# Masks of a two-layer graph attention kernel: made in the layer-2 stretch, diagonal on VectorE, four adjacency buffers

**Profile.** How to read it: one execution, slowest core, us unless ns; L and a number is a source line. 1 busy time by engine, 2 the same in 40 slices (tenths; PEclk the granted TensorE clock), 3 DMA queues, 4 the chain that set the end, 5 groups by cost and what they waited for, 6 DMA issues and landing times.

```text
span 920.1 us, 24734 instructions
## 1 busy us (share of the span) xinstructions
PE 795.0 (86%) x9409; PEld 727.0 (79%) x9409; DVE 697.7 (76%) x1445; ACT 574.0 (62%) x1809; POOL 236.2 (26%) x327
## 2 busy tenths in 40 slices
PE   1537996999989999899989999899989999999491
PEld 1427885989888988899878988889888988988370
DVE  3469746988787977889777977889687977992471
ACT  1854868686748765686748765686758675653301
POOL 0000300130532225130522226130533225102333
PEclk9959999999999999999999999999999999999786
DMA  6314311533144131622144131633144132301211
GB/s 189 127 46 156 122 59 56 180 113 101 46 150 156 36 110 59 229 89 105 41 151 156 36 110 59 202 115 105 41 150 157 36 110 63 96 16 43 76 47 56
DMA packets 46736, 91.91 MB, mean 100 GB/s; under 512 B 5712, under 2 KB 32016, under 8 KB 45584
## 3 DMA queue, kind: packets, MB, share of 16 engines
q1 hardware_dynamic: 46608, 90.23, 29.7%
HBM read 73.27 MB, written 8.55 MB: 89 GB/s over the span
## 4 chain that ended last, share of the span: by engine, by line
PE 59%; ACT 11%; DVE 9%; issue 9%; DMA 5%; POOL 5%; SPq 1%; POOLq 0%; ACTq 0%; DVEq 0%
PE acc L552 12%; PE acc L553 12%; PE acc L554 12%; PE proj_ps L518 10%; DVE p L898 5%; DMA x_t<-in_x_dram 4%; PE proj_ps L494 4%; PE misc_ps L494 3%; PE htr_ps L502 3%; POOL rstd L841 2%; ACT raw L723 2%; PE xtr_ps L468 2%; POOL rstd L839 1%; ACT z L665 1%; POOL rstd L843 1%
## 5 line engine op out<-in xcount | busy, mean ns | idle before, releaser
L552 PE MATMUL acc<-v,p 128*128 128x129 f16 (+1 forms) x2560 | 508.5, 233 | 19.4 <-DVE p L898 18.4
L553 PE MATMUL acc<-v,p 128*128 128x129 f16 (+1 forms) x2560 | 507.7, 231 | 0.0
L554 PE MATMUL acc<-v,p 128*128 128x129 f16 (+1 forms) x2560 | 507.7, 232 | 0.0
L898 DVE SCALAR_TENSOR_TENSOR p<-G,ug,mask 128x1024 f32<-128x1024 f32 x256 | 326.4, 1278 | 8.1 <-DMA G<-g_rows 8.1
L552 PEld LDWEIGHTS acc<-v,p 128*128 128x128 f16 x2560 | 253.9, 99 | 28.3 <-issue 20.0
L553 PEld LDWEIGHTS acc<-v,p 128*128 128x128 f16 x2560 | 252.8, 99 | 14.9
L554 PEld LDWEIGHTS acc<-v,p 128*128 128x128 f16 x2560 | 251.1, 98 | 7.5
L850 POOL TENSOR_SCALAR_AFFINE_SELECT mask<-mask 128x128 int8<-128x128 int8 x64 | 71.7, 1120 | 351.2 <-DVE mask L891 351.1
L654 ACT ACTIVATE z<-acc,rden 128x128 f32<-128x128 f32 x256 | 91.4, 365 | 69.1 <-DVE rden L911 67.2
L518 PE MATMUL proj_ps<-w,hT 128*128 128x258 f32 x480 | 115.2, 382 | 8.1 <-ACT raw L770 6.7
L518 PEld LDWEIGHTS proj_ps<-w,hT 128*128 128x128 f32 x480 | 86.6, 190 | 21.8 <-ACT raw L770 7.7
(11 more groups left out here) (111 smaller groups left out, 1062.3 us busy)
## 6 DMA issues: line engine op xcount, KB each, us to landing
adj<-in_adj_dram SPq DMA_DIRECT2D x64, 512.0 KB, 4.4
G<-g_rows SPq DMA_DIRECT2D x40, 512.0 KB, 4.4
x_t<-in_x_dram SPq DMA_DIRECT2D x64, 128.0 KB, 4.3
mask<-mask SPq DMA_DIRECT2D x8, 1024.0 KB, 6.4
y<-in_x_dram SPq DMA_DIRECT2D x64, 128.0 KB, 2.4
out_dram<-y SPq DMA_DIRECT2D x64, 128.0 KB, 1.7
hT<-in_L_gnn_W_dram SPq DMA_DIRECT2D x2, 256.0 KB, 3.2
w<-in_L_gnn_W_dram SPq DMA_DIRECT2D x1, 512.0 KB, 7.4
```

Of the source, the lines that this page charges most:

```text
L552: nc.tensor.matmul(dst, p_hi, v_lo, start=(s == 0), stop=False)
L553: nc.tensor.matmul(dst, p_hi, v_hi, start=False, stop=False)
L554: return nc.tensor.matmul(dst, p_lo, v_hi, start=False, stop=(s == T - 1))
L898: nc.vector.scalar_tensor_tensor(out=p[:, (par + u) % 2, s, :], in0=G1[:, u % 2, :], scalar=ug1[:, par, 0, s * H + u:s * H + u + 1], in1=m ...
```

**Timings so far.**

| what | value |
|---|---|
| time, median | 921.66 us |
| profiled execution, its time and its span | 921.86 us, 920.1 us |
| TensorE (PE) busy | 795.0 us (86%) |
| VectorE (DVE) busy | 697.7 us (76%) |
| ScalarE (ACT) busy | 574.0 us (62%) |
| GpSimd (POOL) busy | 236.2 us (26%) |
| diagonal by GpSimd, L850 | 71.7 us, 64 times |
| PE waits for an x tile (`xtr_ps <- DMA x_t`) | 17.0 us in 7 waits, 3.5 us at most |
| DMA of one adjacency tile | 512 KB, median 4.4 us to landing |

**Computes.**

```python
# x: 8 x 1024 x 256 f32, adj: 8 x 1024 x 1024 int32; layer 1: H=4, F=128; layer 2: H=1, F=256
def gat_layer(x, mask, W, a_src, a_dst, bias, concat):
    xl = (x @ W).reshape(B, N, H, F)
    asrc = jnp.einsum('bnhf,hf->bnh', xl, a_src)
    adst = jnp.einsum('bnhf,hf->bnh', xl, a_dst)
    e = leaky_relu(asrc[:, :, None, :] + adst[:, None, :, :], 0.2)
    e = jnp.where(mask[..., None], e, -1e9)
    attn = softmax(e, axis=1)
    out = jnp.einsum('bsdh,bshf->bdhf', attn, xl)
    return (out.reshape(B, N, H * F) if concat else out.mean(axis=2)) + bias

mask = (adj > 0) | jnp.eye(N, dtype=bool)[None]
h = elu(gat_layer(x, mask, W1, att_src1, att_dst1, b1, concat=True))
h = gat_layer(h, mask, W2, att_src2, att_dst2, b2, concat=False)
out = layernorm(x + h)
```

**Modification.** The masks of batch i+1 are made in slots 31 to 38 instead of 9 to 20. The diagonal block is made by VectorE, as the larger of (adj > 0) and an identity tile, so a mask tile takes two or three VectorE instructions and none on GpSimd. Layer 2 reads the mask buffer itself, and the DMA copy is gone. There are four adjacency buffers (`AR = 4`), so four adjacency tiles instead of two are loaded at slot 0.

```diff
-        adj_t = [sb(f"adj{k}", [P, N], I32) for k in range(2)]
+        adj_t = [sb(f"adj{k}", [P, N], I32) for k in range(AR)]
-        mask2 = sb("mask2", [P, T, N], U8)
             def mask_slot(i, s):
-                return s + 1 if first(i, 0) else L_PROJ1[s]
+                return s + 1 if first(i, 0) else S1 - 1 + s
                 def load_adj(b, s, i):
-                    if not first(i, 0) or s >= 2:
-                        hold(sp, mask_compared, b * T + s - 1)
-                    sp.dma_start(adj_t[s % 2][:], adj[b, s * P:(s + 1) * P, :]).then_inc(adj_loaded[s % 2], 16)
+                    if not first(i, 0) or s >= AR:
+                        hold(sp, mask_compared, b * T + s - AR + 1)
+                    sp.dma_start(adj_t[s % AR][:], adj[b, s * P:(s + 1) * P, :]).then_inc(adj_loaded[s % AR], 16)
-                        if l1 and L == S1:
-                            hold(sp, p1_ready, S1 * (i + 1))
-                            if l2:
-                                hold(sp, p2_ready, i * T)
-                            sp.dma_start(mask2[:], mask[:, par, :, :]).then_inc(mask_copied, 16)
                         if nxt and L == 0 and not first(i, 0):
-                            for s in range(2):
+                            for s in range(AR):
                                 load_adj(i + 1, s, i)
                             for n in range(XR):
                                 load_x(i + 1, n, i)
-                        for s in range(2, T):
-                            if nxt and L == mask_slot(i, s - 2):
+                        for s in range(AR, T):
+                            if nxt and L == mask_slot(i, s - AR):
                                 load_adj(i + 1, s, i)
-                def add_own_edges(b, par, s):
...
                 def make_mask(b, par, s):
-                    if s == 0 and not first(b, 2):
-                        dve.wait_ge(mask_copied, 16 * (b - 1))
-                    dve.wait_ge(adj_loaded[s % 2], 16 * (4 * b + s // 2 + 1))
-                    nc.vector.tensor_scalar(mask[:, par, s, :], adj_t[s % 2][:], 0.0, None, ALU.is_gt).then_inc(mask_compared, 1)
+                    if not first(b, 2):
+                        dve.wait_ge(p2_ready, (b - 2) * T + s + 1)
+                    dve.wait_ge(adj_loaded[s % AR], 16 * (T // AR * b + s // AR + 1))
+                    own = slice(s * P, (s + 1) * P)
+                    for cols in (slice(0, s * P), slice((s + 1) * P, N)):
+                        if cols.start < cols.stop:
+                            nc.vector.tensor_scalar(mask[:, par, s, cols], adj_t[s % AR][:, cols], 0.0, None, ALU.is_gt)
+                    nc.vector.scalar_tensor_tensor(out=mask[:, par, s, own], in0=adj_t[s % AR][:, own], scalar=0.0, in1=ident[:],
+                                                   op0=ALU.is_gt, op1=ALU.max).then_inc(mask_compared, 1)
-                                                   in1=mask2[:, s, :], op0=ALU.max, op1=ALU.mult).then_inc(p2_ready, 1)
+                                                   in1=mask[:, 1 - par, s, :], op0=ALU.max, op1=ALU.mult).then_inc(p2_ready, 1)
```

More of the change, by code:

```diff
@@ L30 @@
 XR = 4
+AR = 4
 UNITS = 5
@@ L173, in one_pass @@
             w2_ready = sem("w2_ready")
-            adj_loaded = [sem(f"adj_loaded{k}") for k in range(2)]
+            adj_loaded = [sem(f"adj_loaded{k}") for k in range(AR)]
             x_loaded = [sem(f"x_loaded{k}") for k in range(XR)]
@@ L178, in one_pass @@
             mask_compared = sem("mask_compared")
-            mask_ready = sem("mask_ready")
             p1_ready = sem("p1_ready")
@@ L217, in one_pass @@
             G1_loaded = [sem(f"G1_loaded{q}") for q in range(2)]
-            mask_copied = sem("mask_copied")
             v1_scaled = sem("v1_scaled")
@@ L859, in body @@
                     for L in range(SLOTS + 1):
-                        for n in range(T):
-                            if nxt and L == mask_slot(i, n):
-                                add_own_edges(i + 1, 1 - par, n)
                         if l2 and 1 <= L - S1 <= T:
@@ L886, in make_mask @@
                 def make_mask(b, par, s):
-                    if s == 0 and not first(b, 2):
-                        dve.wait_ge(mask_copied, 16 * (b - 1))
-                    dve.wait_ge(adj_loaded[s % 2], 16 * (4 * b + s // 2 + 1))
-                    nc.vector.tensor_scalar(mask[:, par, s, :], adj_t[s % 2][:], 0.0, None, ALU.is_gt).then_inc(mask_compared, 1)
+                    if not first(b, 2):
[7 more added lines that the diff above has]
+                                                   op0=ALU.is_gt, op1=ALU.max).then_inc(mask_compared, 1)
                 def weights1(b, par, u, s):
                     if u == 0:
-                        dve.wait_ge(mask_ready, b * T + s + 1)
+                        dve.wait_ge(mask_compared, b * T + s + 1)
                     if s == 0:
@@ L904, in weights2 @@
                         dve.wait_ge(G2_loaded, 16 * i)
-                        dve.wait_ge(mask_copied, 16 * i)
                     nc.vector.scalar_tensor_tensor(out=p[:, par, s, :], in0=G2[:], scalar=ug2[:, 0, s:s + 1],
-                                                   in1=mask2[:, s, :], op0=ALU.max, op1=ALU.mult).then_inc(p2_ready, 1)
+                                                   in1=mask[:, 1 - par, s, :], op0=ALU.max, op1=ALU.mult).then_inc(p2_ready, 1)
                 def invert1(i, m):
@@ L1133, in start @@
                 def start():
+                    if split:
+                        dve.wait_ge(ident_ready, 1)
                     dve.wait_ge(params1_loaded, 16 * 4)
```

**Outcome.** Slower: a run takes 2.2% more time than it did.

The changed kernel takes 941.57 us (median of 4 runs, 941.21 to 943.6), 1.0221 times the kernel before (95% interval 1.0187 to 1.0255). One more run of the kernel before took 925.49 us, so that its median is 923.58 us of 4 runs. The changed kernel is slower by over 1%, whether by over 2% the interval leaves open, and the time is inside the range of the prediction. The profiled execution took 943.6 us, with a span of 941.8 us.

The account below looks back on a forecast made before the run. The prediction took TensorE to set the pace almost everywhere. Queue cost less mask gain, 3.5 - 1 = 2.5 us in seven batches, gave 17 us; 921.7 + 17 - 4 is about 934 us, 8 in 10 between 918 and 946.

Parts of the forecast that it names:

- The queue term: Start of each batch: two more adjacency tiles, 1.05 MB at 303 GB/s, ahead of x cost 3.5 us in seven batches.
- The first batch, 4 us gained: First batch: VectorE waits for adjacency loads, nearly all of 9.7 us; four buffers remove part, 4 us off the end.
- Masks out of layer 1, 1 us a batch gained: Layer-1 stretch where the next batch's masks were made: freeing VectorE there returns 1 us a batch.
- The bound of 1.8 us: Mask-making stretches, 377 to 417 us: freeing VectorE can return at most 1.8 us a batch, as TensorE is nearly full.
- The diagonal on VectorE, 0.9 us a mask: Layer-2 slots: a mask in three pieces takes 0.9 us instead of 0.69 on VectorE, and the slots have room.
- idle about a quarter of the layer-2 stretch: Layer-2 stretch: VectorE uses 11.23 of 16.00 us and idles about a quarter, while TensorE is full.
- The way to the other side: Batch start: without the mask copy the last store issues 2 to 3 us sooner, x lands no later; about 914 us.

**Why the prediction was right, and which of its terms were not.**

**The main cause.** The kernel became slower because two more adjacency tiles stand ahead of x on the load queue at the start of each batch, while TensorE waits for x. TensorE's waits for x rose from 17.0 to 32.1 us, and with nothing changed but the order, x issued ahead of the adjacency tiles, the changed kernel takes 907.2 us and not 941.6. The kernel before gains as well by that order (904.8 us), and it loses by one tile more ahead of x that nobody reads (934.8 us).

**The queue term, 3.5 us later for x in each of seven batches, 24.5 us: right in kind, too large as a wait.** It was worked out from 1.05 MB, the two more tiles, at 303 GB/s. The transfers ran at 375 GB/s (1.05 MB in 2.8 us), and in one turn followed through the landing of x, counted from the issue of the row `G1` ahead of the adjacency tiles, moved by 2.65 us (11.37 against 8.72). The prediction spread 17.0 us of waiting over seven batches, 2.4 us each; but 3.5 us of it is the very first load, which the change leaves as it was, and one batch does not wait in either kernel. The other six waits grew by 2.0 to 3.4 us, 15 us in all. The Trainium skill says in "DMA: Bandwidth & Descriptors", section "Queues, rings and completion order", that each DMA engine takes the descriptors of one ring in order; the trace agrees, since x landed behind everything issued before it, at 383.59 us, with the last of the four adjacency tiles at 383.24.

**What the term left out: the clock.** In the changed kernel the granted clock fell behind all six of the longer waits (to a mean of 0.52 to 0.76 over 6 us), in the kernel before behind three of the six, and with x issued first it stayed at 1.00 from 95 to 840 us. The same 68 matmuls behind x take 4.60 us at 1.00 and 6.80 us at a mean of 0.68, a part of them at 1.2 instead of 2.4 GHz. TensorE's busy time rose by 7.0 us for the same 9409 matmuls. Wait and clock, 15.1 + 7.0, are 22.1 us, and the spans differ by 21.7.

**The first batch, 4 us gained: wrong.** The prediction took VectorE's 9.7 us of waiting for adjacency tiles there as time partly on the path. Those waits went away, but the reduction that needs all of the first projections started at 40.01 us and not at 40.13, behind a ScalarE copy in both kernels. Further on, TensorE's wait for the first x tile of batch 1 began at 77.33 us in the kernel before and at 77.22 in the changed one: 0.1 us gained. With x issued first and two-deep loads put back in the first batch alone, 7.6 us of waiting came back and the time rose by 1.1 us, within the spread. The step that failed here is the reading of an idle time as a cost without the chain behind it. The line of VectorE's first reduction over the projections, before and then after (start, us, operation, idle before and its end):

```profile
40.13 0.21 DVE L982 TENSOR_REDUCE amax<-ab 128x4 f32<-128x32 f32 x1 [0.75 <-ACT raw L700]
```

```profile
40.01 0.21 DVE L968 TENSOR_REDUCE amax<-ab 128x4 f32<-128x32 f32 x1 [1.78 <-ACT raw L692]
```

The masks came sooner, and VectorE only waits longer (1.78 against 0.75 us) for the same ScalarE copy. The ends of the two waits for x of batch 1, before and then after (start of the transposition, us, wait in brackets):

```profile
77.94 0.44 PE L468 MATMUL xtr_ps<-ident,x_t 128*128 128x128 f32 x2 [0.60 <-DMA x_t<-in_x_dram]
```

```profile
79.86 0.69 PE L460 MATMUL xtr_ps<-ident,x_t 128*128 128x128 f32 x2 [2.64 <-DMA x_t<-in_x_dram]
```

**Masks out of layer 1, 1 us a batch gained: nothing.** The bound of 1.8 us was TensorE's idle time in two stretches of one turn, and it stayed 1.85 us against 1.81, although VectorE's busy time in the second, 17 us long, fell from 17.00 to 15.31. With x issued first, the old place with the diagonal on GpSimd takes 904.4 us, and the new place with the diagonal on VectorE 904.2, once an activation tile goes ahead of the mask in VectorE's order. What can be said for the new place is that it bears the diagonal on VectorE: in the old place that cost 4.9 us (909.3 against 904.4).

**The diagonal on VectorE, 0.9 us a mask: about right.** The durations of the pieces add up to 69.7 us for 64 masks, 1.09 each, against 43.9; but the records of one mask's pieces overlap at their ends, and the time that they cover, from the start and end of each, is 60.3 us, 0.94 a mask. In the layer-2 slots it fits, as predicted: given back to GpSimd, the changed kernel with x first takes 906.2 and not 907.0 us, and with the activation tile first 906.4 and not 904.2. What it did cost there was indirect: an activation tile stood behind the mask in VectorE's order, the second projection waited 2.0 us for it, and with that tile ahead of the mask the kernel took 2.8 us less. The same reading took VectorE to idle about a quarter of the layer-2 stretch; by 11.23 us of 16.00 it idled 30%.

**The way to the other side** was that residual tiles would arrive earlier without the mask copy, and the last store with them. It did not happen: in one turn followed through, the last store was issued 6.4 us after the layer-2 stretch in both kernels (367.92 us after 361.50, and 371.79 after 365.40), and x landed later behind it. The 914 us given for this way is also not what its terms give: 921.7 less 7 and 4 is about 911.

So the mechanism was right, and the nearness of the sum is in part luck. It gave 13 us more, and the time rose by 20 (the spans by 21.7). The queue term, 24.5 us, met the 22.1 of wait and clock because two errors pointed opposite ways: the wait was taken 9 us too large, and 7 us of clock were left out. The gains of 4 and 7 us were not there; these 11 us, less the 2 by which the queue term was still too large, are the 8 or 9 by which the sum fell short of the spans.

**What to carry to other kernels.**

Where one engine issues all loads from one queue, a deeper prefetch is not free: look at what stands behind it in the queue, and issue first what is needed first; here a swap of two loops was worth 17 us in the kernel before and 34 in the changed one. An engine's idle time is a cost only if the chain of waits goes through it, and a full engine only if the one that sets the pace waits for it. When work is moved into a full slot, look which small instruction behind it another engine is waiting for.

**What the hardware showed that was not expected.**

VectorE's mask pieces do not always take the same time. A piece of 128x896 took 0.61 us at 328.83 us, where GpSimd was idle, and 1.06 us at 356.54 us, where GpSimd's `L840` (0.96 us from 356.15) ran beside it; the two rows of VectorE and the one of GpSimd are from the timeline of the changed kernel.

```profile
328.83 0.61 DVE L876 TENSOR_SCALAR mask<-adj 128x896 uint8<-128x896 int32 x1
...
356.54 1.06 DVE L876 TENSOR_SCALAR mask<-adj 128x896 uint8<-128x896 int32 x1
```

```profile
356.15 0.96 POOL L840 TENSOR_TENSOR y<-y,bias 128x256 f32<-128x256 f32 x1 [0.38 <-DMA y<-in_x_dram]
```

Of the sixteen pieces of this size in that trace, the eleven that no GpSimd instruction overlaps took 0.59 to 0.63 us; the four that began while `L840` was running all took 1.06; one that `L840` joined 0.24 us after its start took 0.59. That the one slows the other is what the overlap suggests; no run here separates them.

The pieces are dear for their size: the mask in one piece of 1024 columns takes 686 ns in the kernel before, while in the changed kernel the pieces of 128 columns take 250 ns and the diagonal piece of 128 columns 292 ns, by its groups split by shape:

```profile
L877 DVE SCALAR_TENSOR_TENSOR mask<-adj,ident 128x128 uint8<-128x128 int32 x64 | 18.7, 292 | 0.0
...
L876 DVE TENSOR_SCALAR mask<-adj 128x128 uint8<-128x128 int32 x16 | 4.0, 250 | 0.0
```

The Trainium skill says in "VectorE: DVE Perf Modes", section "The TRN2 errata — SBUF-src ops pay a fixed extra latency per instruction", that VectorE's instructions that read from SBUF, the on-chip memory, carry a fixed cost each, whatever their size; the trace agrees, with an eighth of the columns at more than a third of the time.
